# The first stage of a fused graph-layer kernel: order of its loads, its walk computation and the next stage's constants

## The edit

In the first stage, x beyond its first ten tiles and the index loads of GpSimd's queue are issued once the constants and the weights have landed. Four constants of the score pass (`we`, `iota`, `wr`, `bo_e`) are loaded behind x. The walk is worked out in four pieces, each after ten tiles, and its transfers are issued after tile 31. The clearing of the scores stands at VectorE's start, the clearing of `coef` and `ab_b` in the third piece. The branch's weights are loaded in the score pass, behind its first edge-attribute load; the first branch product, the first v + e store, and the later use of `pick` wait for them. `pick` has moved to another part of SBUF.

```diff
-        pick = weights[:, 11400:11400 + H + CH + 128]
+        pick = region_r[:, ET * (RW + 2) + R_BO:ET * (RW + 2) + R_BO + H + CH + 128]
         of_head, of_chunk, to_rows = pick[:, 0:H], pick[:, H:H + CH], pick[0:H, H + CH:H + CH + 128]
         ends_c = weights[:, 11600:11600 + 4 * CH].rearrange("p (k c) -> p k c", k=4)
         back_c = weights[:, 11700:11700 + 2 * CH].rearrange("p (k c) -> p k c", k=2)
...
-        CONST_A, CONST_B = 16 * 7, 16 * 9
+        CONST_A, CONST_B, CONST_W, CONST_MIX = 16 * 5, 16 * 4, 16 * 2, 16 * 8
 
         block = ctx.enter_context(nc.Block())
 
@@ -422,25 +422,30 @@
                 sp.dma_start(rows[cut, :], a["rows"][cut]).then_inc(c_a, 16)
             sp.dma_start(cols[:, :], a["cols"]).then_inc(c_a, 16)
             sp.dma_start(blockm[:, :], a["blockm"]).then_inc(c_a, 16)
+            sp.wait_ge(c_a, CONST_A)
+            sp.wait_ge(c_w, CONST_W)
             for i in range(1, NT // XC):
                 load_x(i)
-
-
-
-            sp.wait_ge(walk_ready, 1)
...
+            sp.dma_start(we[:, :], a["w_e"]).then_inc(c_b, 16)
+            sp.dma_start(iota[:, :], a["iota"]).then_inc(c_b, 16)
+            sp.dma_start(wr[:, :, :], a["w_r"].rearrange("(c p) n -> p c n", p=128)).then_inc(c_b, 16)
+            sp.dma_start(bo_e[:, :], a["bo_e"]).then_inc(c_b, 16)
+
+            def move_walk():
+                sp.wait_ge(walk_ready, 1)
...
+                    sp.dma_start(jb_all, jb_d.rearrange("i s -> (i s)").partition_broadcast(T)).then_inc(walk_in, 16)
...
-            twice(sp, NT, store_a)
+            store_a(0, 0)
+            store_a(1, 1)
+            for first, end in ((1, 16), (16, NT // 2)):
+                with sp.Fori(first, end) as it:
+                    store_a(it * 2, 0)
+                    store_a(it * 2 + 1, 1)
+                if first == 1:
+                    move_walk()
...
             sp.wait_ge(mkv_done, NT)
...
-            sp.wait_ge(state_ready, 1)
+            sp.wait_ge(state_ready, 2)
+
+            def load_branch():
+                sp.dma_start(wmq, a["w_mq"].rearrange("(c p) n -> p c n", p=128)).then_inc(c_mix, 16)
+                sp.dma_start(wmo, a["w_mo"].rearrange("(c p) n -> p c n", p=128)).then_inc(c_mix, 16)
+                sp.dma_start(wm1, a["w_m1"].rearrange("(c p) n -> p c n", p=128)).then_inc(c_mix, 16)
+                sp.dma_start(wm2, a["w_m2"].rearrange("(c p) n -> p c n", p=128)).then_inc(c_mix, 16)
+                sp.dma_start(pick, a["pick"]).then_inc(c_mix, 16)
...
+            load_mix(0, 0)
...
                         load_ab(k + AHEAD, (s + AHEAD) % SB, ab_regs[s % SU])
+                    if k == LAGV:
+                        sp.wait_ge(c_mix, CONST_MIX)
                     if s >= LAGV or not (isinstance(b, int) and b == 0):
...
+                    if k == 0:
+                        load_branch()
...
+            pool.wait_ge(c_a, CONST_A)
+            pool.wait_ge(c_w, CONST_W)
+            pool.dma_start(wz[:, :], a["dst_last"].broadcast_to((SI, EP))).then_inc(dst_c_in, 16)
...
+            pool.dma_start(src_t[:, :], a["src_t"]).then_inc(dst_c_in, 16)
+            pool.dma_start(dst_t[:, :], a["dst_t"]).then_inc(dst_c_in, 16)
...
+                        if b == 0:
+                            pe.wait_ge(c_mix, CONST_MIX)
...
-            act.dma_start(wcat, a["w_gnn"].rearrange("(c p) n -> p c n", p=128)).then_inc(c_a, 16)
-            act.dma_start(wmkv, a["w_mkv"].rearrange("(c p) n -> p c n", p=128)).then_inc(c_a, 16)
-            act.wait_ge(c_a, CONST_A)
+            act.dma_start(wcat, a["w_gnn"].rearrange("(c p) n -> p c n", p=128)).then_inc(c_w, 16)
+            act.dma_start(wmkv, a["w_mkv"].rearrange("(c p) n -> p c n", p=128)).then_inc(c_w, 16)
+            act.wait_ge(c_w, CONST_W)
...
-            dve.wait_ge(dst_c_in, 96)
-            dve.wait_ge(walk_steps, 4)
...
+            order(nc.vector.memset(scores, 0.0))
+
+            def count_steps():
+                dve.wait_ge(dst_c_in, 128)
+                dve.wait_ge(walk_steps, 4)
...
+                for s in range(SU):
+                    order(ts(wl, wf, walk_s[:, 0, s:s + 1], 0.0, ALU.is_lt, ALU.add, accum_out=walk_s[:, 1, s:s + 1]))
+                order.reset()
+
+            def place_steps():
+                order(ts(walk_s[:, 2, :], walk_s[:, 1, :], float(EP - 1), float(T), ALU.min, ALU.mult))
...
+                dve.sem_inc(walk_ready, 1)
+                nc.vector.memset(walk.rearrange("p w n -> p (w n)"), 0).then_inc(setup_ready, 1)
+                order.reset()
+
+            def split_dst():
+                order(ts(dst_p, dst_c, 7, None, ALU.logical_shift_right))
...
+                ts(mask_c, mask_c, BIG, -BIG, ALU.mult, ALU.add).then_inc(mask_ready, 1)
+                order(nc.vector.memset(coef, 0.0))
+                order(nc.vector.memset(coef[0:2, :], 1.0))
+                order(nc.vector.memset(coef[0:1, :], 128.0))
+                order(nc.vector.memset(ab_b, 0.0))
+                order.reset()
+
+            def shifts():
+                dve.wait_ge(walk_in, 64)
+                order(ts(jneg, jb_all, -1.0, node[:, 0:1], ALU.mult, ALU.subtract))
+                dve.sem_inc(state_ready, 1)
+                order.reset()
+
+            between = (count_steps, place_steps, split_dst, shifts)
 
 
             def ln(t, u):
@@ -1483,15 +1521,12 @@
                         x_stats(t + u + XC, u)
                     x_roots(i + 1)
                     a_pair(t, False)
+                    between[i]()
                 else:
                     a_pair(NT - 2, False, last_pair=True)
             phi_k(NT - 1, 1)
 
             dve.wait_ge(state_done, NT + 1)
-            order(nc.vector.memset(coef, 0.0))
...
             dve.wait_ge(walk_in, 64)
-            ts(jneg, jb_all, -1.0, node[:, 0:1], ALU.mult, ALU.subtract).then_inc(state_ready, 1)
-            order(nc.vector.memset(scores, 0.0))
...
-            dve.wait_ge(c_b, CONST_B)
+            dve.wait_ge(c_mix, CONST_MIX)
```

More of the change, by code:

```diff
@@ L305, in build @@
         psum = ctx.enter_context(nc.psum_tensor("psum", [128, 8, 512], F32))
-        c_a, c_b, c_ff, c_walk = sem("const_a"), sem("const_b"), sem("const_ff"), sem("const_walk")
+        c_w, c_mix = sem("const_w"), sem("const_mix")
+        c_a, c_b, c_ff = sem("const_a"), sem("const_b"), sem("const_ff")
         dve_o, act_o, pool_o = sem("dve_order"), sem("act_order"), sem("pool_order")
@@ L319, in build @@
         setup_ready = sem("setup_ready")
-        ONES_SET, WALK_CLEAR, SKIP_ROW = 1, 2, 3
+        ONES_SET, SKIP_ROW, WALK_CLEAR = 1, 2, 3
         m_in = [sem(f"m_in{u}") for u in range(2)]
@@ L346, in build @@
         ve_stored = [sem(f"ve_stored{r}") for r in range(RK)]
-        pad_in = sem("pad_in")
         meta_ready = sem("meta_ready")
@@ L442, in _ @@
-            with nc.allow_non_contiguous_dma(reason="one row to every partition"):
-                sp.dma_start(jb_all, jb_d.rearrange("i s -> (i s)").partition_broadcast(T)).then_inc(walk_in, 16)
+            sp.dma_start(we[:, :], a["w_e"]).then_inc(c_b, 16)
+            sp.dma_start(iota[:, :], a["iota"]).then_inc(c_b, 16)
+            sp.dma_start(wr[:, :, :], a["w_r"].rearrange("(c p) n -> p c n", p=128)).then_inc(c_b, 16)
+            sp.dma_start(bo_e[:, :], a["bo_e"]).then_inc(c_b, 16)
@@ new lines, in move_walk @@
+            def move_walk():
+                sp.wait_ge(walk_ready, 1)
+                sp.dma_start(walk_d.rearrange("w (i s) -> i w s", s=SU), walk_i[:, :, :]).then_inc(walk_out, 16)
+                sp.dma_start(jb_d, walk_s[:, 3, :]).then_inc(walk_out, 16)
+                sp.wait_ge(ab_ready, 1)
+                sp.dma_start(ab_d.rearrange("h (p n) -> p h n", p=T), dst_ab).then_inc(ab_out, 16)
+                sp.wait_ge(mask_ready, 1)
+                sp.dma_start(mask_d.rearrange("(p n) -> p n", p=T), mask_c).then_inc(ab_out, 16)
+                sp.wait_ge(setup_ready, WALK_CLEAR)
+                sp.wait_ge(walk_out, 32)
+                sp.dma_start(walk[0:1, 0, 0:STEPS], walk_d[0:1, :]).then_inc(walk_in, 16)
+                sp.dma_start(walk[0:1, 1, LAGQ:LAGQ + STEPS], walk_d[1:2, :]).then_inc(walk_in, 16)
+                sp.dma_start(walk[0:1, 2, LAGP:LAGP + STEPS], walk_d[2:3, :]).then_inc(walk_in, 16)
+                with nc.allow_non_contiguous_dma(reason="one row to every partition"):
+                    sp.dma_start(jb_all, jb_d.rearrange("i s -> (i s)").partition_broadcast(T)).then_inc(walk_in, 16)
@@ L463, in _ @@
                           (kv_more.rearrange("p r w d -> p (r w d)"), 8)):
[L464 to L473, removed]
+                sp.dma_start(to[T:128], a["x"][0:3 * n, :].rearrange("(p r) d -> p (r d)", p=3)).then_inc(c_mix, 16)
             for u in range(2):
                 sp.wait_ge(a_stored[u], 16 * 7 * (NT // 2))
-            sp.wait_ge(state_ready, 1)
+            sp.wait_ge(state_ready, 2)
[5 more added lines that the diff above has]
```

(59 more changed lines are left out.)

## What the kernel has to compute

```python
xn = _layernorm(x, axis=-1)                                  # x: 6250 x 256, 100000 edges sorted by dst
x = x + gnn(xn, edge_index, edge_attr_64, ...) + mix(xn, ...)
x = x + experts(_layernorm(x, axis=-1), ...)
# gnn: edge attention, 8 heads of 32
q, k, v = xn @ Wq.T + bq, xn @ Wk.T + bk, xn @ Wv.T + bv     # reshaped to (n, 8, 32)
e = edge_attr @ We.T
alpha = einsum('ehc,ehc->eh', q[dst], k[src] + e) / sqrt(32)
w = softmax of alpha over the edges of one dst
out = segment_sum((v[src] + e) * w, dst) + xn @ Wskip.T + bskip
# mix: linear attention with phi(t) = t + 1 if t > 0 else exp(t), then a 256-1024-256 layer, two layernorms
# experts: 8 experts of three 256 x 256 layers, mixed by a softmax gate
```

## Where the time went without the edit

| | |
|---|---|
| time of three launches | 3426.93, 3442.12, 3447.18 us, median 3442.12 |
| the profiled launch | 3422.67 us, its span 3420.5 us |
| PE (TensorE) busy | 3130.3 us, 92% |
| PEld (weight loads) busy | 2439.6 us, 71% |
| DVE (VectorE) busy | 2798.1 us, 82% |
| ACT (ScalarE) busy | 1690.1 us, 49% |
| POOL (GpSimd) busy | 1666.5 us, 49% |
| HBM | 425.33 MB read, 163.37 MB written |

### Profiler output for the unedited kernel

The page is one execution under the profiler, slowest core; times in us unless marked ns, Lnnn a source line. Parts: engine busy times, 40 slices in busy tenths (PEclk is TensorE's granted clock), DMA queues, the critical chain, the costliest instruction groups (busy, mean ns, idle before and its releaser), DMA issues.

```text
span 3420.5 us, 71878 instructions
## 1 busy us (share of the span) xinstructions
PE 3130.3 (92%) x17162; PEld 2439.6 (71%) x17162; DVE 2798.1 (82%) x5782; ACT 1690.1 (49%) x4461; POOL 1666.5 (49%) x1834
## 2 busy tenths in 40 slices
PE   4997899999999999999999488888889999999999
PEld 3776566666666666666666355555579999999999
DVE  6786789889888899888998989998877677776775
ACT  1222334434344343333443356655567777777776
POOL 2222777777777777777777268877720000000000
PEclk9998899999999999999999699999999999999999
DMA  7345999999999999999999377777710000000000
GB/s 184 116 123 142 250 262 262 265 268 270 262 261 260 253 269 266 253 249 263 269 268 259 108 226 226 225 228 229 226 42 18 12 18 12 12 18 12 16 14 9
DMA packets 521332, 592.15 MB, mean 173 GB/s; under 512 B 188089, under 2 KB 397272, under 8 KB 520996
## 3 DMA queue, kind: packets, MB, share of 16 engines
q1 hardware_dynamic: 310638, 347.54, 35.0%
q0 software_dynamic: 202016, 232.77, 26.0%
q10 hardware_dynamic: 8473, 9.56, 0.9%
HBM read 425.33 MB, written 163.37 MB: 172 GB/s over the span
## 4 chain that ended last, share of the span: by engine, by line
PE 57%; DVE 11%; issue 9%; DMA 8%; SPq 6%; POOL 3%; DVEq 3%; ACT 1%; another core or an unknown queue 1%; ACTq 0%; POOLq 0%
PE psum L750 10%; PE psum L752 10%; PE psum L751 10%; PE psum L968 8%; PE psum L812 5%; PE psum L828 5%; DMA ve_d<-weights 3%; PE psum L883 2%; PE psum L892 2%; POOL weights L660 2%; DMA weights<-kv_tab,idx 2%; DVEq L1709 2%; DMA region_r<-kv_tab,idx 2%; DVE weights L1515 2%; DVE region_s L1706 1%
## 5 line engine op out<-in xcount | busy, mean ns | idle before, releaser
L660 POOL DMA_INDIRECT weights<-kv_tab,idx x450 | 552.0, 1227 | 250.1 <-issue 173.9
L828 PE MATMUL psum<-region_x,weights 125*125 x1800 | 487.9, 394 | 67.9 <-issue 31.6
L968 PE MATMUL psum<-region_s 125*125 125x264 f32 x1800 | 453.0, 400 | 71.6 <-DVE region_s L1706 69.3
L812 PE MATMUL psum<-we,weights 64*125 64x256 f32 x1800 | 517.5, 407 | 0.0
L1272 ACT ACTIVATE region_s<-psum,bns 128x250 f32<-128x250 f32 x800 | 403.4, 555 | 229.5 <-PE psum L752 229.5
L1142 ACT ACTIVATE weights<-psum,region_s 125x250 f32<-125x250 f32 x450 | 211.6, 470 | 541.4 <-PE psum L820 325.4
L1759 DVE TENSOR_TENSOR parts_h<-region_s,parts_h 128x500 fp32r<-128x500 f32 x400 | 270.8, 682 | 241.2 <-ACT parts_h L1276 207.1
L968 PEld LDWEIGHTS psum<-region_s 125*125 125x125 f32 x1800 | 304.4, 187 | 220.1 <-DVE region_x L1695 64.3
L828 PEld LDWEIGHTS psum<-region_x,weights 125*125 125x125 f32 x1800 | 320.5, 189 | 173.5 <-issue 134.4
L812 PEld LDWEIGHTS psum<-we,weights 64*125 64x125 f32 x1800 | 298.4, 185 | 181.7 <-issue 153.2
L660 POOL DMA_INDIRECT kv_more<-kv_tab,idx x300 | 370.4, 1235 | 98.0 <-issue 80.2
(11 more groups left out here) (260 smaller groups left out, 7438.1 us busy)
## 6 DMA issues: line engine op xcount, KB each, us to landing
region_s<-ve_d SPq DMA_DIRECT2D x450, 256.0 KB, 3.0
ve_d<-weights SPq DMA_DIRECT2D x225, 256.0 KB
ve_d<-kv_more SPq DMA_DIRECT2D x150, 256.0 KB
weights<-in_attr_t SPq DMA_DIRECT2D x450, 62.5 KB
ve_d<-region_r SPq DMA_DIRECT2D x75, 256.0 KB
kv_tab<-region_s SPq DMA_DIRECT2D x50, 224.0 KB
region_s<-ab_d SPq DMA_DIRECT2D x450, 1.0 KB
weights<-kv_tab,idx POOLq DMA_INDIRECT x450
```

Of the source, the lines that this page charges most:

```text
L660: nc.gpsimd.indirect_dma_start(kg[r][0:T, w, :], None, kv_tab, bass.IndirectOffsetOnAxis(idx[:, r, w:w + 1], 0)).then_inc(gathered[r], 16)
L812: last = mm(psum[0:T, s % 2, w * D:(w + 1) * D], att_b[:, s % RP, w * T:(w + 1) * T], we[:, :], start=True, stop=True)
L828: last = mm(psum[0:T, 2 + s % 2, w * D:(w + 1) * D], hott[:, s % RA, w * T:(w + 1) * T], q_all[:, bass.ds(j, 1), :].rearrange("p o d -> p ...
L968: last = mm(bank, hot[:, s, w, :], pv[:, s, w, 0:PV], start=(w == 0), stop=(w == 1))
```

## Timing with the edit

Slower: a run takes 0.85% more time than it did.

| | before | after |
|---|---|---|
| median | 3440.41 us (3426.93 to 3449.44, 10 runs) | 3467.47 us (3452.54 to 3476.98, 10 runs) |
| ratio | | 1.0085, 95% interval 1.0062 to 1.0108 |
| span of the profiled execution | 3420.5 us | 3459.3 us |
| mean granted clock | 0.976 | 0.967 |
| PE busy | 3130.3 us | 3153.6 us |

The kernel became slower by some 27 us between the medians, 29 by the ratio. The two profiled executions lie 38.8 us apart, more than the medians: part of that distance is the executions' own.

What follows compares the result with a forecast made beforehand. Where the change acts, SyncE's queue was taken to bound the kernel first, with TensorE busy 92.64 of 100 us in the loop. The terms 6 - 9 - 3 + 6 = 0 us gave 3440 us, range 3416 to 3459.

Steps and rivals of the forecast that it cites:

- The start: First stage's start: first two tiles some 17 us sooner but wait for their stores; third tile gains about 6 us.
- The walk pieces in the loop: First-stage loop: three VectorE pieces of about 5 us each, TensorE having perhaps 2 us of work beyond each; cost about 9 us.
- slower case: Loop and seam: full-length TensorE stops, clock falling after each, branch weights holding first steps; 15 + 3 + 5 - 6 = 17 us more.
- The walk's transfers in the loop: First-stage loop: the walk transfers now hold up stores in mid-loop, costing about 3 us.
- The seam between the stages: Between stages: constants' 7.27 us leave the path, 2.5 MB of weights share queues with first gathers; about 6 us gained.

## Review

### Why the prediction was wrong

It said 3440 us, no change; measured were 3467.47 against 3440.41, a ratio of 1.0085. The main cause is the walk work in the loop. With the walk's three large pieces of VectorE work and the index loads back at VectorE's start, and all else of the change kept, the kernel took 3439.64 us, a ratio of 1.0017 (0.9994 to 1.0039): about 23 of the 29 us were gone.

- **The start: right.** It said that x's issue, the walk's transfers and the stores decide when the third tile starts, that the first two tiles' head start is lost, and that the third gains about 6 us. It started at 54.39 and not 61.19, 6.8 us earlier; three more traces with the same start have it at 54.66 to 56.55. The head start was 13.9 us where 17 were estimated. How little it counts was shown by the run with the walk back at the start: its first tile began 19 us later, its third 1.49 us later.
- **The walk pieces in the loop: the step that failed, as a size.** It took about 5 us for each piece and 2 us of work on TensorE beyond it, so 9 us for three. They cost 21.8 us by the tiles' starts (6.9, 6.9 and 8.0). Against the run that has them at the start, 19.8. The 2 us of work were right: TensorE ran on for 2.2 to 2.3 us after each piece began. Two other terms were too small. First, VectorE was away from its norms for 5.9, 6.6 and 6.2 us and not 5 (behind the first piece it took 1.06 us to its next norm, with nothing in the trace that it waited for), and TensorE stood 4.14, 4.60 and 4.41 us, 13.2 in all and not 9. Second, the clock, which the sum put at nothing. During each stop the granted clock fell to the lower level, and the matmuls behind it took 0.63 us where 0.40 is usual, so tiles 12, 22 and 32 took 6.98, 6.85 and 7.01 us. With zero matmuls on TensorE during the stops those tiles took 5.00 us each, which shows that these 2 us a piece are the clock's. The forecast had put the clock in its slower case alone.
- **The walk's transfers in the loop: undersized.** It said 3 us; they cost 7.8. They took 3.5 us of SyncE's queue, the first store behind them took 3.27 us to issue where 0.8 is usual, and tile 34 waited 9.24 us for stores. In the kernel before they stood ahead of the first store, so the change paid in the loop for their removal there. Moved to ScalarE's queue they cost 1.8 us with the walk's work in the loop and 6.9 with it at the start; why these two differ stays open.
- **The seam between the stages: wrong sign.** It said 6 us gained, because the wait for the last constants leaves the path. The first product did come earlier, 13.3 us behind the last tile's start and not 23.7. But the next product, the branch's first, then waited 22.89 us for the 2.5 MB of weights, the last part of which landed 15.48 us after its issue began, among gathers. TensorE's clock stood at the lower level from 345.5 to 396.3 us and for some 17 us from 417.0, 68 us in all, where the kernel before had 41 us of it (322.5 to 339.4, 353.2 to 360.0 and 380.5 to 397.4). The first edge sum came 45.50 us behind the last tile and not 32.72, the 13th 89.64 and not 76.82: 13 us lost, and 9 to 11 in three more traces with the same seam. With the weights loaded behind the last tile the first sum came after 34.41 us, the 13th after 84.52, and the kernel's time stayed at 3467.70. So a part of the seam is the weights' place, and what the time shows of it is less than the measurement resolves.

The sum was to be 6 - 9 - 3 + 6. The traces show 6.8 - 21.8 - 7.8 - 12.8, which is 35.6 lost by the 13th edge sum. At the 51st, against a second trace of the kernel before, the lag is 31.6 us, and the runs' ratio says 29 with an interval of 21 to 37. Behind the last edge sum the kernel after is some 6 us quicker than the one before (1524.7 against 1530.8 and 1530.5 us), a term that the forecast did not have. With the walk's work at the start, its transfers on ScalarE's queue in the loop and the weights behind the last tile, the ratio was 0.9974 (0.9951 to 0.9998). So what remains of the change does no harm and may be worth up to half a per cent; but what the traces show of such a gain lies behind the last edge sum (1524.9 us), as the third tile came 4.5 us earlier there than in the kernel before, and the 13th edge sum 4.8 us later.

The slower case of the forecast named the three mechanisms that came true, stops as long as the pieces, a fallen clock and late branch weights, and came to 3459 us. Its stops and its clock, 15 and 5 us as its sum reads, were near what the traces show (13.2 and 5.8). It too had the walk's transfers at 3 us and not 7.8, and at the seam it only cancelled the gain, where 9 to 13 us were lost.

The Trainium skill's page "TensorE: Matmul & The Clock Gate", Part 1, says that the array's clock is 1.2 or 2.4 GHz by how busy it has been recently. By that rule a stop can leave a tail at half speed; the trace agrees, with 0.63 us a matmul behind each of the three.

### What to carry to other kernels

Before you move work from a start-up phase into a loop, ask what ends the start-up: here it was the queue of loads and stores, so 15 us of vector work beside it cost next to nothing (the third tile came 1.49 us later), and in a loop in which TensorE is 93% busy they cost some 20 us. One long piece cost a stop of 4.1 to 4.6 us and a tail of 2 us at half clock; the two-buffer chain gave TensorE only the rest of one tile, 2.2 to 2.3 us of work, to run on. Whether shorter pieces, one a tile, would have fitted into the loop was not tried. A load that is moved behind the start of the next stage must still land before its first reader, and there it shares the DMA engines with that stage's own traffic.

### What the runs showed that was not expected

- A loop of tiles stood still for stores although SyncE's queue had issued the transfers ahead of them in 3.5 us (241.42 to 244.92). From 241.8 to 248.5 us the DMA engines moved 70 GB/s at a share of 0.30, less than in the loop of the kernel before (120 GB/s at 0.41 between 200 and 300 us). Transfers of 0.8 MB held the stores up without filling the engines on average. Most of it comes with the first four, of which the two large ones move 0.39 and 0.20 MB to DRAM: with the transfers on ScalarE's queue and the walk's work at the start, tile 33 came 10.65 us after tile 32 where 5.25 was usual, before the last four were issued; tile 34 then took 6.65 us, tiles 35 and 36 the usual 4.83 and 5.03. Which of the four it is was not tried.
- A pass became quicker in whose loop the change edits nothing. From the last edge sum of the score pass to the end the kernel before took 1530.8 and 1530.5 us in its two traces; the kernel after and the five experiments took 1524.7 to 1527.4. Most of the 3 to 6 us arise in the pass that sums the edges. The cause is open; with that pass in it, the kernel's time says less about the first stage than the tiles' starts do.
- The same kernel, before, needed 172.5 us from its first to its 51st edge sum in one execution and 180.4 us in another, with the same first 13 sums to 0.1 us. A difference of a few microseconds between two traces of the score pass is not evidence for a change.
